# Row statistics of the later batches: two accumulating passes on ScalarE in place of VectorE's statistics instructions

### Which function is being tuned?

```python
h = relu((x - mean(x, -1)) / sqrt(var(x, -1) + 1e-5))          # the normalisation that the change touches
c = relu(bn1(conv1d(h.T, conv1_w, 0)))
x_conv = relu(bn2(conv1d(c, conv2_w, 8)) + h.T).T
A = exp(-dist(h @ w_se.T + b_se)) * adj
x_nmp = A @ relu(h @ w_msg.T + b_msg)
out = x + gru(concat(x_conv, x_nmp), h)                         # gates r, z, n
```

### What does the change do?

For batches 8 to 31, VectorE's four statistics and four aggregate instructions are left out. ScalarE makes two passes over the same rows in their place: four accumulating copies (sums), one scaling to the negative mean, four accumulating squares with that mean as bias, each waiting for the one before. VectorE then makes the variance from the sums in one small instruction, and takes the mean from ScalarE's tile. The ScalarE passes stand at the end of the leaf before the one in which the normalisation is done; the loads of the input are asked for one leaf earlier. Batches 0 to 7 stay as they were.

```diff
         mv = sb("mv", [P, NB, 2])
-        ve, rt, r0, nt = (sb(n, [P, NB]) for n in ("ve", "rt", "r0", "nt"))
+        ve, rt, r0, nt, xsum, xsq, nmean = (sb(n, [P, NB]) for n in ("ve", "rt", "r0", "nt", "xsum", "xsq", "nmean"))
         ln = [sb(f"ln{i}", [P, 2, NB]) for i in range(2)]
         turn = [ctx.enter_context(nc.psum_tensor(f"turn{i}", [P, NB, P], F32)) for i in range(KD)]
         c1p = [ctx.enter_context(nc.psum_tensor(f"c1p{i}", [P, E, PHASES], F32)) for i in range(KD)]
         kp = [ctx.enter_context(nc.psum_tensor(f"kp{i}", [P, G, E], F32)) for i in range(KRING)]
         x_in = [sem(f"x_in{i}") for i in range(2)]
         first_x_in = [sem(f"first_x_in{i}") for i in range(G)]
-        loading, aggregating = sem("loading"), sem("aggregating")
+        loading, aggregating, stat_step = sem("loading"), sem("aggregating"), sem("stat_step")
         pad_ready, bst_ready, mv_ready, ve_ready, rt_ready, ln_step, ln_ready = map(sem, (
...
 
+        def act_stats(act, j):
+
+            x_arrived(act, j)
+            act.wait_ge(scales_ready, 1)
+            act.wait_ge(ln_ready, j)
+            x, done = x_of(j), 9 * (j - G)
+            for i in range(NB):
+                wait(act, stat_step, done + i)
+                nc.scalar.activation(sq_junk[:, :], x[:, i, :], ACT.Copy, accum_out=xsum[:, i:i + 1]).then_inc(stat_step, 1)
+            act.wait_ge(stat_step, done + NB)
+            nc.scalar.activation(nmean[:, :], xsum[:, :], ACT.Copy, scale=-1.0 / D).then_inc(stat_step, 1)
+            for i in range(NB):
+                act.wait_ge(stat_step, done + NB + 1 + i)
+                nc.scalar.activation(sq_junk[:, :], x[:, i, :], ACT.Square, bias=nmean[:, i:i + 1],
+                                     accum_out=xsq[:, i:i + 1]).then_inc(stat_step, 1)
+
+        def dve_variance(dve, j):
+
+            dve.wait_ge(stat_step, 9 * (j - G + 1))
+            nc.vector.tensor_scalar(ve[:, :], xsq[:, :], 1.0 / D, EPS, ALU.mult, ALU.add).then_inc(ve_ready, 1)
+
         def act_root(act, j):
...
             step(nc.vector.tensor_scalar(ln[j % 2][:, 0, :], r0[:, :], H_SCALE, None, ALU.mult))
-            nc.vector.scalar_tensor_tensor(out=ln[j % 2][:, 1, :], in0=mv[:, :, 0], scalar=-1.0,
-                                           in1=ln[j % 2][:, 0, :], op0=ALU.mult, op1=ALU.mult).then_inc(ln_ready, 1)
+            if j < G:
+                nc.vector.scalar_tensor_tensor(out=ln[j % 2][:, 1, :], in0=mv[:, :, 0], scalar=-1.0,
+                                               in1=ln[j % 2][:, 0, :], op0=ALU.mult, op1=ALU.mult).then_inc(ln_ready, 1)
+            else:
+                nc.vector.tensor_tensor(ln[j % 2][:, 1, :], nmean[:, :], ln[j % 2][:, 0, :], ALU.mult).then_inc(ln_ready, 1)
 
...
 
-        loads_x = lambda g, p: batches(g, p, lambda g, q: max(0, first_turn(g, q) - 3))
-        stats = lambda g, p: batches(g, p, lambda g, q: first_turn(g, q) - 1)
+        loads_x = lambda g, p: batches(g, p, lambda g, q: max(0, first_turn(g, q) - 4))
+        stats = lambda g, p: batches(g, p, lambda g, q: first_turn(g, q) - 2)
+        norms = lambda g, p: batches(g, p, lambda g, q: first_turn(g, q) - 1)
         h_outs = lambda g, p: batches(g, p, lambda g, q: first_turn(g, q) + 1)
...
                     act_tap_high(act, leaf + 2)
-                for j in stats(g, p):
+                for j in norms(g, p):
                     act_root(act, j)
...
                     act_y_out(act, j)
+                for j in norms(g, p):
+                    act_rows(act, j)
                 for j in stats(g, p):
-                    act_rows(act, j)
+                    act_stats(act, j)
                 if g == LAST:
...
                 g, p = divmod(leaf, NLEAF)
-                for j in stats(g, p):
-                    dve_stats(dve, j)
+                for j in norms(g, p):
+                    dve_variance(dve, j)
                 if leaf:
...
                         dve_tap_rest(dve, p + 2)
-                for j in stats(g, p):
+                for j in norms(g, p):
                     dve_norm(dve, j)
```

### What did one profiled run look like?

One profiled execution on the slowest core, in us unless ns is written; L12 is line 12 of the kernel. 1 busy time (PEld: TensorE's weight loads), 2 busy tenths in 40 slices (PEclk: granted clock), 3 DMA queues, 4 the chain that ended last, 5 costly groups with the idle time before them and its releaser, 6 DMA issues.

```text
span 1993.9 us, 27756 instructions
## 1 busy us (share of the span) xinstructions
PE 1911.8 (96%) x9114; PEld 937.4 (47%) x9114; DVE 1621.8 (81%) x2270; ACT 1018.0 (51%) x1458; POOL 327.9 (16%) x241
## 2 busy tenths in 40 slices
PE   4898889999999999998999999999999999999997
PEld 4543344444444444444454545454545454545453
DVE  7689997889688868976888888888888888888885
ACT  4825474446444531345555555555555555555553
POOL 1000110011001100111222221212222222121212
PEclk9999999999999999998999999999999999999999
DMA  6213335433544355327363636353535354444441
GB/s 218 87 74 132 108 110 185 174 127 118 203 138 133 117 189 154 104 80 185 67 124 64 125 63 123 66 116 74 112 78 111 78 107 82 103 86 99 90 85 21
DMA packets 264940, 224.87 MB, mean 113 GB/s; under 512 B 142549, under 2 KB 225386, under 8 KB 264618
## 3 DMA queue, kind: packets, MB, share of 16 engines
q1 hardware_dynamic: 247210, 190.19, 38.7%
q10 hardware_dynamic: 17024, 33.56, 4.6%
q0 software_dynamic: 640, 0.28, 0.1%
HBM read 157.39 MB, written 66.59 MB: 112 GB/s over the span
## 4 chain that ended last, share of the span: by engine, by line
PE 54%; DVE 0%; ACT 0%; POOL 0%; POOLq 0%; issue 0%; DVEq 0%; ACTq 0%
PE pg L1749 37%; PE px L1792 9%; PE pu L1769 4%; PE pu L1759 2%; PE pu L1782 1%; POOL al L1422 0%; DVE mg L1645 0%; POOLq L1259 0%; ACT L1505 0%; ACT ah L1510 0%; DVE mg L1642 0%; ACT lin_right L1492 0%; ACT sf L1489 0%; ACT sf L1488 0%; DVE nn L1586 0%
## 5 line engine op out<-in xcount | busy, mean ns | idle before, releaser
L507 PE MATMUL kp<-chs,wring 128*128 128x512 f16 x1984 | 618.8, 389 | 17.7 <-issue 7.1
L507 PE MATMUL kp<-cls,wring 128*128 128x512 f16 x992 | 385.3, 388 | 0.0
L507 PEld LDWEIGHTS kp<-chs,wring 128*128 128x128 f16 x1984 | 191.7, 97 | 272.6 <-issue 27.3
L1422 POOL TENSOR_TENSOR al<-ex,ah 128x512 f16<-128x512 f32 x128 | 163.7, 1279 | 609.3 <-ACT ah L1510 609.3
L1749 PE MATMUL pg<-ch,y_room 128*128 128x512 f16 x768 | 260.1, 380 | 0.0
L1749 PE MATMUL pg<-nh,y_room 128*128 128x512 f16 x768 | 260.0, 379 | 0.0
L421 ACT ACTIVATE chs<-work_room 128x1048 f16<-128x1048 f32 (+1 forms) x104 | 112.0, 1077 | 238.4 <-PE kp L507 171.1
L1657 DVE SCALAR_TENSOR_TENSOR ex<-ex,mask_t 128x512 f32<-128x512 f32 x128 | 138.2, 1079 | 49.3 <-ACT ex L1505 45.2
L427 DVE TENSOR_TENSOR cls<-work_room,chs 128x1048 f16<-128x1048 f32 (+1 forms) x104 | 144.9, 1394 | 32.9 <-ACT chs L421 32.9
L1510 ACT ACTIVATE ah<-ex 128x512 f16<-128x512 f32 x128 | 80.6, 630 | 174.8 <-DVE ex L1657 171.1
L507 PEld LDWEIGHTS kp<-cls,wring 128*128 128x128 f16 x992 | 96.0, 97 | 123.8 <-issue 3.5
(11 more groups left out here) (269 smaller groups left out, 3358.4 us busy)
## 6 DMA issues: line engine op xcount, KB each, us to landing
wring<-tap_scratch SPq DMA_DIRECT2D x57, 512.0 KB, 3.6
wring<-tap_scratch SPq DMA_DIRECT2D x24, 768.0 KB, 4.4
conv_scratch<-y_room ACTq DMA_DIRECT2D x8, 2048.0 KB, 10.5
spare<-h_scratch SPq DMA_DIRECT2D x32, 512.0 KB, 5.5
spare<-in_adj SPq DMA_DIRECT2D x64, 256.0 KB, 6.6
out_t<-in_x SPq DMA_DIRECT2D x128, 128.0 KB, 3.0
xc_t<-conv_scratch SPq DMA_DIRECT2D x32, 512.0 KB, 9.1
adj_t<-in_adj SPq DMA_DIRECT2D x64, 256.0 KB, 7.1
```

Of the source, the lines that this page charges most:

```text
L507: last = nc.tensor.matmul(kp[(2 * leaf + ob) % KRING][:, :, :], w[:, t, k, ob * P:(ob + 1) * P], x[:, :, k, t:t + E], start=(i == 0), stop ...
L1422: nc.gpsimd.tensor_tensor(al[m % 2][:, :], ex[m % 2][:, :], ah[m % 2][:, :], ALU.subtract)\
```

### What were the times without the change?

| | |
|---|---|
| median of 3 runs | 1991.97 us (1991.87 to 1993.01) |
| the profiled execution: its own time, its span | 1995.82 us, 1993.9 us |
| busy over the span: PE, DVE, ACT, POOL | 1911.8, 1621.8, 1018.0, 327.9 us |
| mean granted TensorE clock | 0.986 |
| four ScalarE row activations (L327, 128x256), mean of one | 590 ns |
| ScalarE high half of an operand (L421, 128x1048), mean of one | 1077 ns |

### What was expected?

VectorE was taken to bound the first group, TensorE the second and third. Of 16.9 us idle, about 6 us recovered, little lost later: 1992 - 6 = 1986 us, range 1974 to 2002.

### What happened to the run time?

Change in run time: +0.65%.

| | before | after |
|---|---|---|
| median of four runs | 1992.4 us | 2004.7 us (2003.73 to 2007.95) |
| ratio of the two | | 1.0065, 95% interval 1.0053 to 1.0077 |
| the profiled execution: its own time, its span | 1995.82, 1993.9 us | 2003.73, 2001.9 us |
| busy: PE, DVE, ACT | 1911.8, 1621.8, 1018.0 us | 1908.1, 1579.4, 1123.2 us |

The kernel is slower by 12.3 us. Over the span VectorE did get 42 us of work less and ScalarE 105 us more. The two spans differ by 8.0 us only, since the profiled execution of before took longer than its median.

The account below looks back on a forecast made before the run.

Parts of the forecast that it names:

- What VectorE's relief is worth: First group's leaves: VectorE bounds, TensorE stands idle 16.9 us in three slices; that is all that can be won.
- What the passes cost ScalarE: On ScalarE: eight passes of 0.60 us each and one small step add 5.0 us for each batch.
- What the first group wins: First group: ScalarE's loop between two batches, 17 to 18 us, gives back most; about 6 us of 16.9 recovered.
- little lost in the later groups: Second and third groups' leaves: TensorE already full, so nothing to gain, and little lost; no size given.
- The strongest way to the other side: VectorE, awaiting ScalarE's sums, falls about 0.5 us behind in 24 batches; TensorE idles later too: 2004 us; slower 0.28.

### Why was the prediction wrong?

The prediction was 1986 us, faster than before; the kernel takes 2004.7 us, slower by 0.65%, outside the stated range of 1974 to 2002 us.

**The main cause.** The passes hold up two groups of batches that had been running without a gap. The batches are taken in four groups of eight; while TensorE runs the convolution products of one group, the batches of the next are normalised, turned (transposed on TensorE), copied out by ScalarE, split by VectorE, which makes the low half, and sent through the pointwise convolution. ScalarE's two passes are a chain of nine steps, each waiting for the one before, 4.9 us for each batch, and ScalarE works through its list in order. In the products of the second and third group TensorE had been busy throughout; with the change it idles 5.8 and 5.5 us there, 8.6 us of it waiting for low halves. What stands behind the passes in ScalarE's list (the high half of a product's operand, the copy out of the batch just turned) starts late, and VectorE, which needs the sums, is held as well. So for the last three batches of each later group the low half is ready 12 to 13 us after the turn, where an undisturbed TensorE comes for it after 10.6 us. The runs show it:

| kernel | low half ready after the turn, last three batches turned during the second group's products, us | TensorE idle, 310 to 505 and 505 to 755 us | time, us |
|---|---|---|---|
| before | 5.7, 4.2, 7.3 | 0, 0 | 1992.4 |
| the change | 12.7, 13.2, 12.4 | 5.8, 5.5 | 2004.7 |
| the passes made, VectorE using its own statistics | 8.5, 11.0, 12.3 | 1.9, 1.9 | 2002.9 |
| the second pass left out, the variance set to one | 7.7, 7.7, 9.5 | 0, 0 | 1983.6 |
| the two passes moved to the head of their leaf | 6.4, 9.1, 11.0 | 0.6, 0.7 | 2003.3 |
| the change for the batches of the first group's products only | 5.7, 4.2, 7.3 | 0, 0 | 1992.5 |

A leaf is one product of the convolution, of two or three taps. The run with the change in the first group only says where the loss lies: outside the first group. The rows between say what it comes from: of the 11.3 us in the later groups 3.8 us come with the passes alone and the rest only when VectorE also waits for their sums; the order of ScalarE's list decides most of it. With the passes moved to the head of their leaf the whole kernel is no faster, because the first group then loses: its idle time grows from 20.0 to 26.1 us.

Point by point:

- *What VectorE's relief is worth.* The prediction saw 16.9 us of idle TensorE in three slices of the first group, bound by VectorE, and called it all that can be won. That held: with the statistics left out on both engines the kernel took 1980.0 us, 12.5 us less than before, and the later groups, busy throughout in either kernel, won nothing.
- *What the passes cost ScalarE.* Predicted 5.0 us for each batch, measured 4.9 us on the timeline: right. The square with a bias tile takes 508 ns in place of the 416 ns assumed; that the steps overlap slightly makes up for it.
- *What the first group wins.* Predicted: the loop of work from one batch to the next, with the passes in it, gives back most, and about 6 us remain. Measured: nothing that the total time shows. The turn of the first batch in the second group ends at 355.90 us after and 357.05 us before, and the kernel with the change for that group's batches alone took 1992.53 us against 1992.48 us. With no statistics on either engine that turn ended at 343.12 us: the relief is worth 13.9 us there, and the passes take 12.8 us of it back. The direction of the argument was right and the term about 6 us too large.
- *The step that failed: "little lost in the later groups".* It had no sum of its own; the prediction gives only that ScalarE was busy 12 to 16 us of 25 in the first group and that TensorE was full from 300 us. A full TensorE says that nothing can be won, not how late an operand may come. What decides is how long before TensorE's use each low half is ready, and the timeline of the kernel before had it: for the last three batches of the second group 3.3 to 6.4 us were in hand, against passes of 4.9 us and VectorE's wait for them. Together the later groups lost 11.3 us by the idle time of TensorE, against a measured total of 12.3 us.
- *The strongest way to the other side.* It named 2004 us, above the prediction's own range, with VectorE waiting for the sums and falling 0.5 us further behind in each of 24 batches. That the time came out so is luck: the batches of the first group come out even, of the other sixteen only six make TensorE wait for a low half, by 0.8 to 1.9 us, and the delay does not grow from batch to batch. That VectorE's wait has a part was right. But moving that wait (89.7 us in 21 waits) gave nothing back: with the variance put at the end of VectorE's leaf, and ScalarE's root with it, the kernel took 2009.8 us, and other waits came in its place, VectorE's for ScalarE's high halves and ScalarE's for the variance. And with the passes made but not used it took 2002.9 us, 10.5 us more than before, with no wait for sums at all.

The Trainium skill, "VectorE: DVE Perf Modes", section "The TRN2 errata — SBUF-src ops pay a fixed extra latency per instruction", says that on ScalarE every instruction that reads SBUF pays a fixed extra time, so that many small operands pay it many times, and advises 512 elements or more. The trace agrees: a summing pass over 256 elements takes 414 ns, where the high half of a batch with 1024 elements takes 1057 ns, so four short ones take 1.66 us for as many elements as one long one. To that is added the reading of the accumulator, 187 ns for each.

How the cost in the first group divides between late high halves, late copies and late sums stays open; the runs show only that together they cancel what VectorE gains. Of the 10.5 us that the passes cost without any use of their sums, 3.8 us are idle time in the later groups and 5.0 us were lost by the second group's first turn (362.09 us in place of 357.05 us); where the rest arose stays open.

### What carries over to other kernels?

Before work is moved to an engine with idle time, look on the timeline for the item that stands behind it in that engine's list, and for how long its consumer can wait; the average busy share says neither. The price of such work need not grow in proportion to its length: here one pass of 2.35 us for each batch cost about 4 us in all, and the second pass, another 2.5 us for each batch, cost 21 us, 11.3 us of it in the later groups, where only then the time in hand was used up. Where the bound changes with the stage, a change may belong in one stage alone, and the test of it is a kernel that has it in one stage.

### What did the runs show of the hardware?

An accumulating activation is two instructions on ScalarE: the pass (414 ns for a copy of 128x256, 508 ns for a square with a bias tile) and a separate reading of the accumulator (186 to 187 ns). VectorE's statistics of the same tile took 413 ns and an aggregate 157 ns in the kernel before. For the four tiles of a batch ScalarE so needed 4.9 us on the timeline, and VectorE 1.9 us.
